# Expert weights written to device memory and read back as rows on all partitions, and the rounding of five sequences moved to the stage before

**Profile.** The page is one execution under the profiler, slowest core; times in us unless marked ns, Lnnn a source line. Parts: engine busy times, 40 slices in busy tenths (PEclk is TensorE's granted clock), DMA queues, the critical chain, the costliest instruction groups (busy, mean ns, idle before and its releaser), DMA issues.

```text
span 1216.0 us, 63130 instructions
## 1 busy us (share of the span) xinstructions
PE 1145.6 (94%) x27065; PEld 956.6 (79%) x27065; DVE 701.1 (58%) x3210; ACT 812.6 (67%) x4656; POOL 140.0 (12%) x226
## 2 busy tenths in 40 slices
PE   4799999999999999999999999998887898999998
PEld 2699999999999999999999999997443787333332
DVE  7555455555555555555555544444567597788774
ACT  1566677777677777777777776675588875656654
POOL 4300000000000000000000000000023032110100
PEclk8555555555555555555555555555899898999999
DMA  4000000000000000000000000000000000000000
GB/s 145 7 9 9 9 13 9 9 9 13 10 9 9 9 14 9 9 9 9 9 5 5 4 5 5 4 5 3 1 1 1 1 2 1 1 18 9 10 18 18
DMA packets 20709, 13.43 MB, mean 11 GB/s; under 512 B 11074, under 2 KB 19851, under 8 KB 20428
## 3 DMA queue, kind: packets, MB, share of 16 engines
q1 hardware_dynamic: 20428, 9.39, 2.9%
HBM read 7.29 MB, written 2.10 MB: 8 GB/s over the span
## 4 chain that ended last, share of the span: by engine, by line
PE 84%; DVE 8%; ACT 3%; issue 2%; POOL 2%; DMA 0%; SPq 0%; DVEq 0%; ACTq 0%
PE bank L634 42%; PE bank L730 7%; PE bank L1342 5%; PE bank L1638 5%; PE bank L713 4%; PE bank L416 4%; PE bank L509 3%; PE bank L1623 3%; PE bank L708 2%; PE bank L725 1%; PE bank L1532 1%; PE bank L369 1%; POOL stat L985 1%; PE bank L1375 1%; DVE gp L2026 1%
## 5 line engine op out<-in xcount | busy, mean ns | idle before, releaser
L634 PE MATMUL bank<-space,whh_hi 128*128 128x8 f16 x16384 | 611.4, 169 | 9.6 <-DVE space L761 5.3
L634 PEld LDWEIGHTS bank<-space,whh_hi 128*128 128x128 f16 x16384 | 529.8, 105 | 33.0 <-DVE space L761 9.4
L761 DVE TENSOR_TENSOR space<-h_f,space 128x16 f16<-128x16 f32 x2048 | 287.9, 175 | 398.6 <-ACT h_f L742 393.6
L742 ACT ACTIVATE h_f<-bank 128x16 f32<-128x16 f32 x2048 | 300.1, 185 | 245.0 <-PE bank L634 237.6
L748 ACT ACTIVATE space<-bank 128x16 f16<-128x16 f32 x2048 | 298.9, 184 | 1.1 <-PE bank L634 1.1
L730 PE MATMUL bank<-space,wih_hi 128*128 128x32 f16 x2048 | 178.3, 188 | 0.0
L634 PE MATMUL bank<-space,whh_lo 128*128 128x32 f16 (+1 forms) x2096 | 145.2, 190 | 0.0
L713 PE MATMUL bank<-xr,wih_lo 128*128 128x32 f16 x512 | 123.3, 241 | 0.0
L1230 ACT ACTIVATE gel<-bank,ebias 128x512 f32<-128x512 f32 x128 | 81.1, 685 | 57.7 <-PE bank L1342 57.7
L416 PE MATMUL bank<-onehot,tab 128*128 128x128 f16 x448 | 116.8, 266 | 0.0
L730 PEld LDWEIGHTS bank<-space,wih_hi 128*128 128x128 f16 x2048 | 114.2, 104 | 0.3 <-issue 0.3
(11 more groups left out here) (295 smaller groups left out, 1610.6 us busy)
## 6 DMA issues: line engine op xcount, KB each, us to landing
space<-in_x SPq DMA_DIRECT2D x28, 129.0 KB, 3.2
out<-res SPq DMA_DIRECT2D x8, 256.0 KB, 2.6
space<-in_wrec SPq DMA_DIRECT2D x1, 768.0 KB, 4.0
space<-in_wx SPq DMA_DIRECT2D x1, 740.5 KB, 8.4
brec<-in_brec SPq DMA_DIRECT2D x1, 260.0 KB
ew<-in_ew SPq DMA_DIRECT2D x1, 256.0 KB, 3.7
sel<-in_sel SPq DMA_DIRECT2D x1, 256.0 KB, 3.4
embt<-in_embt SPq DMA_DIRECT2D x1, 128.0 KB, 2.1
```

Of the source, the lines that this page charges most:

```text
L634: mm = pe.matmul(own[:, m, :], w[:, k, m * P:(m + 1) * P], steps(h, k), start=False, stop=False, skip_group_check=True)
L742: act.activation(h_f[layer][:, s % 2, :, :], own, ACT.Tanh, scale=scale[layer]).then_inc(s_h[layer], 1)
L761: dve.tensor_tensor(h[layer][:, :, s % RINGS[layer], 1, :], h_f[layer][:, s % 2, :, :], h[layer][:, :, s % RINGS[layer], 0, :], ALU.subtra ...
```

**Old kernel.**

| what | before |
|---|---|
| median of 3 runs | 1220.07 us (1219.51 to 1220.11) |
| the profiled execution's own time | 1218.15 us |
| its span in the profile | 1216.0 us |
| busy over the span: TensorE, VectorE, ScalarE, GpSimd | 1145.6, 701.1, 812.6, 140.0 us |
| moved by DMA in all | 13.43 MB |
| first scores of the attention / first spreading product / last expert product (chain of waits) | 950.54 / 1031.89 / 1209.80 us |
| experts of one sequence (chain of waits, bias products at 1081.33 and 1103.97 us) | 22.64 us |

**Task.**

```python
# phase attention (x: 8 x 1024 x 64, layer-normalised)
key_phase = encode(Wk1, bk1, Wk2, bk2) * freq * pi      # encode: tanh(gelu(x W1 + b1) W2 + b2)
query_phase = encode(Wq1, bq1, Wq2, bq2) * freq * pi
key_phasor = cos(key_phase) + 1j * sin(key_phase)
query_conj = cos(query_phase) - 1j * sin(query_phase)
memory = cumsum(key_phasor[..., None] * V[:, :, None, :], axis=1)
retrieved = real(sum(memory * query_conj[..., None], axis=2))
...
# experts (x_flat: tokens x 64, layer-normalised)
gate_logits = x_flat @ Wg + bg + bias
topk_vals, topk_idx = top_k(gate_logits, 2)
topk_w = softmax(topk_vals, axis=-1)
combine = (one_hot(topk_idx, 8) * topk_w[..., None]).sum(axis=1)
h = relu(einsum('td,edh->teh', x_flat, W1) + b1)        # 8 experts, 128 wide
y = einsum('teh,ehd->ted', h, W2) + b2
out = einsum('ted,te->td', y, combine)
```

**Patch.** The split of the weights into two float16 parts, their eight transposes and the selecting products in PSUM are gone. The weights are turned by one float32 transpose to 64 rows (expert and token tile), copied to SBUF and written to a new buffer in device memory. From there eight loads for each sequence read one expert's row of 1024 weights (4 KB) onto all 128 partitions, each after the product that read the expert's row of the sequence before; a ninth load brings the eight rows to eight partitions for the bias product, which is now one float32 product instead of three in bfloat16. VectorE's product of a slot is one instruction of 1024 columns with both operands in SBUF, and so is ScalarE's relu. The freed PSUM banks take the gates and the turned sums. The gates and normalisations of later sequences run three slots earlier, and those of the first two sequences move up inside the attention stage; the last addition of the attention moves behind the first slot. The rounding of sequences 0 to 4 moves from the attention stage into the loop of the second normalisation and the phases.

```diff
         # SyncE
+            def weights_spread(x):
+                sp.wait_ge(s_wgt_c, x + 1)
+                sp.dma_start(kept[x].rearrange("e (t p) -> (e t) p", p=P), wturned[:, :]).then_inc(s_wgt_out, 16)
+                sp.wait_ge(s_wgt_out, 16 * (x + 1))
+                if x == 0:
+                    sp.wait_ge(s_phi, B)
+                for e in range(NE):
+                    if x:
+                        sp.wait_ge(s_gp, NE * (x - 1) + e + 1)
+                    sp.dma_start(wide[:, e, :], kept[x, e].partition_broadcast(P)).then_inc(s_wide_row[e], 16)
+                    if e == 0:
+                        if x:
+                            sp.wait_ge(s_b2, x)
+                        sp.dma_start(weight_rows, kept[x]).then_inc(s_wgt_rows, 16)
...
         # ScalarE
             def relu(n):
-                for half in range(2):
-                    own = slice(half * 512, half * 512 + 512)
-                    act.wait_ge(s_hid, 2 * n + half + 1)
-                    if n >= 2:
-                        act.wait_ge(s_gp, 2 * n + half - 3)
-                    act.activation(gr[:, n % 2, own], banks[n % 2 * 2][:, own], ACT.Relu, bias=ebias[:, n % NE:n % NE + 1],
-                                   scale=unscale[S_E1]).then_inc(s_r, 1)
+                act.wait_ge(s_hid, n + 1)
+                if n >= 2:
+                    act.wait_ge(s_gp, n - 1)
+                act.activation(gr[:, n % 2, :], banks[n % 2 * 2][:, :], ACT.Relu, bias=ebias[:, n % NE:n % NE + 1],
+                               scale=unscale[S_E1]).then_inc(s_r, 1)
...
         # TensorE
-            def combine_turned(x, dst):
-                pe.wait_ge(s_cp, x + 1)
-                for t in range(TT):
-                    mm = pe.transpose(dst.bitcast(F16)[:, t * P:(t + 1) * P], cp[:, t, :], eye16[:, :])
-                mm.then_inc(s_ct, 1)
+            def weights_turned(x, dst):
+                pe.wait_ge(s_wgt, x + 1)
+                pe.transpose(dst, gleft[:, :, :].rearrange("p e t -> p (e t)"), eye[:, :]).then_inc(s_wgt_t, 1)
...
-            def weight(n):
-                b, e = divmod(n, NE)
-                if e == 0:
-                    pe.wait_ge(s_ctc, b + 1)
-                if n == 0:
-                    pe.wait_ge(s_wor, B)
-                for half in range(2):
-                    if n:
-                        pe.wait_ge(s_gp, 2 * n + half - 1)
-                    pe.matmul(bank[6 + half], sel16[:, e, :], ct2[:, b % 2, half * 512:(half + 1) * 512],
-                              start=True, stop=True).then_inc(s_c, 1)
...
-                    for part in range(3):
-                        for half in range(2):
-                            pe.matmul(bank[2][half * D:(half + 1) * D, :], eb2p[:, part, :],
-                                      ct2[:, b % 2, half * 512:(half + 1) * 512], start=(part == 0), stop=False,
-                                      skip_group_check=True)
-                pe.wait_ge(s_gp, 2 * n + 2)
+                    pe.wait_ge(s_wgt_rows, 16 * (b + 1))
+                    for half in range(2):
+                        mm = pe.matmul(bank[2][half * D:(half + 1) * D, :], eb2[0:NE, :],
+                                       weight_rows[:, half * 512:(half + 1) * 512], start=True, stop=False,
+                                       skip_group_check=True)
+                    mm.then_inc(s_b2, 1)
+                pe.wait_ge(s_gp, n + 1)
...
         # VectorE
             for b in range(B):
                 if b + 1 < B:
                     second_in(b + 1)
+                if b >= 3:
+                    rounded(b - 3)
                 second_out(b)
...
-            for b in range(2):
-                rounded(b)
-                absolute(b)
+            absolute(0)
+            rounded(B - 3)
+            absolute(1)
             masked(0)
             memory(0)
...
                 if b < B - 2:
-                    rounded(b + 2)
                     absolute(b + 2)
+                if b in (1, 2):
+                    rounded(B - 3 + b)
...
             def mult(n):
-                for half in range(2):
-                    own = slice(half * 512, half * 512 + 512)
-                    dve.wait_ge(s_r, 2 * n + half + 1)
-                    dve.wait_ge(s_c, 2 * n + half + 1)
-                    dve.tensor_tensor(weighted[:, n % 2, own], gr[:, n % 2, own], banks[3][:, own],
-                                      ALU.mult).then_inc(s_gp, 1)
+                b, e = divmod(n, NE)
+                if n == 1:
+                    dve.wait_ge(s_att, B)
+                elif n >= 2:
+                    dve.wait_ge(s_sec, n - 1)
+                dve.wait_ge(s_r, n + 1)
+                dve.wait_ge(s_wide_row[e], 16 * (b + 1))
+                dve.tensor_tensor(weighted[:, n % 2, :], gr[:, n % 2, :], wide[:, e, :], ALU.mult).then_inc(s_gp, 1)
...
             for n in range(slots):
                 b, e = divmod(n, NE)
+                y, step = divmod(n + 3, NE)
                 mult(n)
...
+                if n == 0:
+                    add_out(B - 1)
```

More of the change, by code:

```diff
@@ L87, in end, with build @@
         self.base, self.n, self.i = self.base + self.per * count, 0, None
-def build(nc, a, out):
+def build(nc, a, out, kept):
     with ExitStack() as ctx:
@@ L193, in build @@
                                                             "att_row_added"))
[L195 to L199, removed]
+        s_gt, s_lg, s_rank, s_lm, s_ex, s_wgt, s_wgt_t, s_wgt_c, s_wgt_out, s_wgt_rows = (
+            sem(n) for n in ("gates_summed", "gates_biased", "gates_compared", "gates_shifted", "gates_exp",
+                             "weights_ready_for_turn", "weights_turned", "weights_copied", "weights_in_dram",
+                             "weight_rows_loaded"))
+        s_wide_row = [sem(f"weights_of_expert{e}_loaded") for e in range(NE)]
+        s_hid, s_r, s_gp, s_b2, s_sec, s_moec, s_moet, s_fin = (
+            sem(n) for n in ("expert_hidden", "expert_relu", "expert_weighted", "expert_bias_summed", "expert_summed",
                              "experts_copied", "experts_turned", "sequence_done"))
@@ L277, in build @@
              (wobd[:, :], a["wobd"]), (ew2[:, :, :], a["ew2"]), (eb2[:, :], a["eb2"]),
-             (sel16[:, :, :], a["sel16"]), (tri[:, :], a["tri"]), (trix[:, :], a["trix"]),
+             (tri[:, :], a["tri"]), (trix[:, :], a["trix"]),
              (group[:, :], a["group"]), (first8[:, :], a["first8"]), (digit[:, :], a["digit"]),
@@ L785, in wide_tables @@
                 pool.wait_ge(s_w[6], 16 * len(loads[6]))
[L786 to L794, removed]
+            if c == 0:
                 link(pool.tensor_tensor(gate_bias[:, 0:NE], gate_bias[:, 0:NE], gate_bias[:, NE:2 * NE], ALU.add))
-            elif c == 6:
+            elif c == 1:
                 link(pool.tensor_copy(groupb[:, :], group[:, :]))
-            elif c == 7:
+            elif c == 2:
                 link(pool.tensor_copy(trixb[:, :], trix[:, :]))
@@ L802, in rec_pool @@
             k, o = behind(g)
-            if k == 1 and 10 <= o < 18:
+            if k == 1 and 10 <= o < 13:
                 wide_tables(pool, link, o - 10)
@@ L883, in build @@
         gdiff = tmp("gdiff", [P, TT, NE, NE])
-        grank, gsel, gc, gleft = (tmp(n, [P, TT, NE]) for n in ("grank", "gsel", "gc", "gleft"))
-        cp = tmp("cp", [P, TT, P], F16)
+        grank, gsel, gc = (tmp(n, [P, TT, NE]) for n in ("grank", "gsel", "gc"))
+        gleft, wturned = tmp("gleft", [P, NE, TT]), tmp("wturned", [NE * TT, P])
         gr = gel[:, :, :, :].rearrange("p e h t -> p e (h t)")
@@ L888, in build @@
         gst = tmp("gst", [P, 3, TT])
-        ct2 = hi_space[:, 0:2 * T].rearrange("p (q t) -> p q t", q=2)
+        wide = rph.rearrange("p (e t) -> p e t", e=NE)
+        weight_rows = whole[0:NE, :]
         slots = NE * B
@@ L922, in _, with output @@
                 some_ids(sp, m)
-            for b in range(B):
+            def weights_spread(x):
[12 more added lines that the diff above has]
+                        sp.dma_start(weight_rows, kept[x]).then_inc(s_wgt_rows, 16)
+            def output(b):
                 sp.wait_ge(s_fin, b + 1)
@@ L926, in _ @@
                              res[:, b * TT:(b + 1) * TT, 0:D]).then_inc(s_out, 16)
+            for x in range(B):
+                weights_spread(x)
+                if x >= 2:
+                    output(x - 2)
+            output(B - 2)
+            output(B - 1)
             sp.wait_ge(s_out, 16 * B)
@@ L1010, in _ @@
                     third_rstd(0)
-                elif b == 6:
+                elif b == 5:
+                    third_rstd(1)
                     gate_pairs(0)
-                    third_rstd(1)
                 read_rstd(b)
[L1015 to L1019, removed]
+            gate_pairs(1)
+            for x in range(2, B):
+                third_rstd(x)
+                gate_pairs(x)
         @block.scalar
@@ L1216, in gate_exp, with weights_copy @@
```

(203 more changed lines are left out.)

26 lines of the change are left out of this document (6 added, 20 removed).

**Estimate beforehand.** VectorE was to bound the expert stage at 19.5 to 20 us a sequence; 24 to 27 us gained there, 1 or 2 before the first expert, the rounding about even, gave 1195 us, between 1184 and 1213.

**Effect.** Change in run time: -2.8%.

| | before | after |
|---|---|---|
| median | 1220.09 us | 1184.45 us (1183.24 to 1189.30) |
| ratio after to before, 95% interval | | 0.9715 (0.9687 to 0.9744) |
| profiled execution, its span | 1218.15, 1216.0 us | 1183.24, 1181.5 us |
| bytes moved by DMA | 13.43 MB | 47.21 MB |

What follows compares the result with a forecast made beforehand.

Steps and rivals of the forecast that it cites:

- The price: Expert stage: taking the weight-spreading products off TensorE saves about 4.9 us of each sequence, leaving it some 17.5 us.
- the forecast of who decides next: Expert stage after the change: VectorE decides, 17.4 us busy a sequence, 19.5 to 20 us with gaps between dependent steps.
- The sum for the experts: Expert stage: about 3 us gained in each of the first six sequences, 4 to 5 in the last two; 24 to 27.
- the start of the experts: Before the first expert: earlier gates and the later last row addition of the attention save 1 or 2 us.
- The rounding: Rounding of five sequences moved out of attention: lengthens the stage it enters by about 4 us, attention gives about the same back.
- The DMA rival: Expert weight loads: 4 MB a sequence takes 21 us, some 25 with the memory trip, ending near 1238 us; slower 0.15.

**Why the time fell, and by more than forecast.**

**The main cause is TensorE's work in the expert stage.** TensorE set the pace of this stage before (busy 39.15 of the 40 us from 1100 on) and sets it after (40.00 of the same 40). The spreading of the weights cost it two products in each slot; DMA now does the spreading, and a sequence went from 22.6 to 18.27 us. With two idle products of the same shape put back into each slot and all else left as changed, a sequence took 21.72 us and the kernel 1208.4 us: 24.0 of the 35.6 us come back from these two products alone. The other 0.9 of the 4.4 us a sequence fits the turned weights: before, eight transposes stood in one slot, with TensorE idle 1.7 us in two sequences ahead of them for the weights; after, there is one transpose. That part was not tried alone.

**The price was named too high, and the forecast of who decides next was wrong.** The prediction took 4.9 us a sequence off TensorE for the spreading products, from the 13.1 us that 43 of them cover in 60 us of the trace before, and left TensorE some 17.5 us. Put back, the sixteen products of a sequence cost 3.45 us, 0.22 us each; the row's own mean of 384 ns for 43 records that cover only 13.1 us shows that the records overlap, so busy time was no price here. TensorE was left with 18.27 us. Then the prediction let VectorE decide, at 19.5 to 20 us, by adding 2 us and more of gaps between dependent steps to its 17.4 us of work, without a row for the gaps. VectorE doesn't decide: without 1.2 us of its work in each sequence the period stayed at 18.27 us. Nor does it need that long: with half of the hidden layer's products left out on TensorE, VectorE paced the stage at 17.6 us a sequence, busy 38.2 to 38.7 of 40 us. Its 18 percent of idle time before the change was mostly waiting for TensorE (10.5 us ahead of its products from 1080 to 1140 us, 7.5 of them ended by the spreading products), and with that engine relieved it went. VectorE's side work fills the time between products, and the gaps within it are mostly under 0.1 us each in the trace after.

**The sum for the experts was hit by luck, by errors that cancel.** Forecast were 24 to 27 us (with the 1 to 2 us ahead of the first expert the prediction's terms make 1191 to 1195 us, and it took the slow end); measured from the first bias product to the last expert product 26.6. But the first sequence, forecast 3 us shorter, is 1.6 us longer. VectorE there holds two mean returns and the last addition of the attention, and from 1030 to 1050 us of the trace after TensorE is busy only 15.91 of 20 us and VectorE 18.72:

```profile
1030.00:1050.00 20.00, 15.91 (x79) 4.49 (x77) 18.72 (x29) 9.03 (x10) 4.13 (x3) 0.91 0.43 153
```

The next six gain 26.2 us where the prediction's terms make about 19.5. The last gains 2.0 us instead of 4 to 5: its slots went from 2.41 to 1.98 us, by the 0.43 us of the two products, and VectorE's lack of side work there bought nothing more, as TensorE set the pace.

**The term that made the difference is the start of the experts.** The prediction gave 1 to 2 us to the earlier gates and the later last addition of the attention; the first bias product came 8.0 us earlier, although the attention began 2.2 us later. Of the 8.0 us, 1.9 are there at the first hidden layer (1024.70 and 1022.85 us), and 6.1 lie between it and the first bias product (11.6 us before, 5.5 after). The timeline before the change shows what stood there:

```profile
1024.70 1.04 PE L1342 MATMUL bank<-xt,wx 128*128 128x512 f16 x4
...
1027.95 0.23 DVE L1976 TENSOR_TENSOR cp<-gleft,cp 128x64 f16<-128x64 f32 x1
...
1028.93 2.01 POOL L993 TENSOR_TENSOR stat<-stat,nhalf 128x8 f32<-128x8 f32 x1 [5.45 <-DVE stat L1906]
...
1029.35 1.01 ACT L1222 ACTIVATE space<-bank 128x1024 f16<-128x1024 f16 x1
...
1031.05 0.69 DVE L1913 TENSOR_TENSOR tmp<-bank,stat 128x512 f32<-128x512 f32 x1 [1.60 <-POOL stat L993]
...
1031.89 1.01 PE L1623 MATMUL bank<-space,sel 128*128 128x512 f16 x2 [2.96 <-DVE tmp L1913]
```

The first hidden layer was done by 1026, but the gates' weights were split only at 1028, and the first spreading product waited until 1031.9 for the attention's last result to leave the bank that it writes. The turned weights were copied by 1030.36, so the bank held this product up by at most 1.5 us. After the change the same weights are turned one attention round earlier (1016.4 us), are in flight by DMA from 1020.5, and need no bank; from the first hidden layer to the first product of the second layer it is 6.5 us instead of 12.3. That the addition itself was put later is worth little: with it put back ahead of the first slot, the second sequence moved by 0.7 us. So most of the 6.1 us is left to the earlier gates; neither they nor the freed bank were tried alone.

**The rounding was rightly taken for no gain, with sizes off.** Forecast for its move out of the attention were 4 us lost in the phase stage and about the same back in the attention. With the rounding put back into the attention the kernel took 1182.46 us; by that trace the move costs 2.5 us in the phase stage, the attention gives back 1.1, and the rest is back by the first bias product. The attention's steady period was 8.80 us with the rounding in it and 8.81 without; only two late sequences were longer with it (10.08 and 9.45 us against 9.38 and 9.19).

**The DMA rival did not come, but the loads are close behind.** The prediction's way to a slower kernel had 21 us of loads a sequence, at the 197 GB/s of an early load, latency included, and some 25 with the trip out to memory and back. The loads of a sequence ran like this (window of the changed kernel while eight rows arrive; the last two numbers are DMA share and GB/s):

```profile
1102.00:1109.00 7.00, 7.00 (x46) 2.11 (x44) 6.73 (x10) 4.78 (x7) 3.16 (x3) 1.00 0.99 373
```

At 373 GB/s the 4.2 MB of a sequence take some 11.3 us of 18.27, an estimate; from 1099 to 1112 us, with the start of the loads in the window, it was 325 GB/s, which makes 13.0 us. In the list of what VectorE waited for from 1045 to 1160 us the loads end one wait:

```profile
DVE gp L2040 <- PE bank L1645: 4.4, 10, 1.0
DVE gp L2040 <- ACT gel L1243: 4.3, 6, 1.3
DVE gp L2040 <- DMA space<-weights_kept: 0.7, 1, 0.7
```

It stands in the fourth sequence, where the first load was issued 3.1 us after the write of the weights to memory, instead of 1.8 in the next two sequences; that sequence took 18.72 us instead of 18.27. Behind this stretch, at the start of the last sequence (1161.21 us), VectorE waited 1.3 us for a load. By the rate there is room for some 1.4 to 1.6 times these loads in a sequence, an estimate from the 13.0 and 11.3 us; the wait in the fourth sequence goes with the late start of its loads.

The Trainium skill, "DMA: Bandwidth & Descriptors", section "Specifications", gives about 358 GB/s of device memory for one core, as half of the 716 GB/s of a stack that two cores share; this kernel runs on one core, and the 373 GB/s of the window at a DMA share of 0.99 lie slightly above that half.

**What to carry to other kernels.**

When an engine is full, an idle share of its neighbour is mostly waiting for it, so the neighbour's next period is better taken as its busy time plus measured gaps than as its busy time over its old share. A fixed row that TensorE only copies to all partitions can go by device memory and DMA where the DMA engines are idle: here 4.2 MB a sequence hid behind 18 us of products and took 3.45 us a sequence off the full engine. What such work costs a full engine is shown by putting it back alone, and the busy time of its rows can be too high: here 4.9 us against 3.45. Look also at the seam between two stages: some 6 us stood there behind late gates and a bank, more than any one sequence gained.

**What the runs showed of the hardware.**

VectorE's float32 product gained nothing from having both operands in SBUF. With one operand in PSUM 512 columns took 683 ns, and a product of the same shape from SBUF alone took as long in the same 60 us of the trace before:

```profile
L1958 DVE TENSOR_TENSOR gdiff<-gdiff,order 128x512 f32<-128x512 f32 x3 | 2.0, 682 | 0.0
```

The product of 1024 columns took 1221 ns, so the 0.14 us less than twice 683 ns come from one instruction instead of two. The Trainium skill, "VectorE: DVE Perf Modes", section "The perf-mode tier table (the rule you actually need)", has float32 products of two tensors at the base rate from either memory; the trace agrees, at 1.19 and 1.33 ns a column.

TensorE's granted clock was 0.50 (the 1.2 GHz level) over the whole recurrence, from 30 to 840 us, with TensorE busy 800 of 810 us in the kernel before and in the changed one alike. Behind it the clock rose at different times in different executions. From 860 to 870 us it was 1.00 (the 2.4 GHz level) in the changed kernel's profile and still 0.50 in that of the kernel with the attention's last addition put back ahead of the first slot, which changes nothing in this stretch. The latter was 1.2 us ahead where the recurrence ends (846.51 against 847.71 us) and 3.8 us behind at the end of the token choice (892.61 against 888.80 us), so the later rise goes with 5.0 us. That fits the scatter of some 6 us among executions of one kernel; in the other six profiles the same instruction stands between 887.67 and 889.07 us. So differences of 1 to 2 us are read here from intervals within a trace and not from medians.
